# A top-k graph layer on one core: W_gcn after the aggregation, first products between the tiles, another way of counting, row statistics on VectorE, no waits at block ends

## The chip, the cores and the metric

The kernel runs on one core of a Trainium2 chip. The metric is the device time of one execution in microseconds; of a kernel the median of several runs is given. Beside it stands one profiled execution with its own span, from the first to the last instruction. PE is the matrix engine (PEld its weight loads), DVE the vector engine, ACT the scalar engine, POOL GpSimd, SP the engine that only issues transfers here.

## What is computed

With N = 8192 nodes of 128 features and a dense 8192 x 8192 adjacency in which about one entry in 250 is not zero:

```python
sim = jnp.tanh(adj * simlar)                 # called with simlar = adj
filt = sim * (adj > 0).astype(sim.dtype)
vals, idx = jax.lax.top_k(filt, T)           # T = 350 of a row are kept
...
h2 = jnp.tanh(h @ W_proj + b_proj)
feat = jax.nn.relu(new_adj @ (h2 @ W_gcn) + b_gcn)
...
x = _layernorm(x + feat)                     # over the 128 features
```

No row has 350 positive entries with these inputs, so the top 350 of a row are all its positive entries and `new_adj` is tanh(max(adj, 0) * adj). The kernel counts an upper bound of the positive entries of each row on the way and has a slow path, behind a flag, for inputs where a row has more; it isn't entered here. All products are fp32.

## The kernel before

**Tiles and blocks.** The output has 8 blocks of 1024 rows (`IB`). A block is summed over 16 tiles, each 128 partitions x (4 chunks x 1024 columns) fp32, 2 MB. Tiles stand in a ring of 8 slots (`ring`); tile t of a block uses slot t % 8. For each tile SP issues the load (L290) once PE's sums (`bank_product`) and DVE's pair (`paired`) have left the slot. DVE then takes max(a, 0) (L432), or max(a, 0) * a in one instruction (L434). ACT squares the tiles that only had the max (L351; `ACT_TILES`, ten of sixteen), and takes tanh (L354). PE sums the tile into `accT` (L607): 8 products of 128 x 512, with the rows of `v_sb` as weights. Each fp32 product is two records in the trace, so a tile is 16 records and a block 256.

**Counting.** Every second tile DVE also folds the two newest finished tiles (`fold_tiles`, two tiles behind its own squares): a sum of halves to bf16 (L448), a second sum (L454), a compare with zero (L464, or L458 for the first pair), an add to `marks` (L466). So one mark stands for four entries. PE adds up the marks of a block in 16 small products (L620) after tile 5 of the next block.

**Start.** Before block 0, PE makes the hidden layer from xT in 16 products (`hidden`, L585), ACT adds the bias and takes tanh (L345), PE multiplies by W_gcn (`make_v`, 64 products, L594), ACT copies the result into `v_sb` (L359). The first five pieces of xT are loaded ahead of tile 0, the other eleven ahead of tile 1.

**Epilogue of a block**, done during the next one, at fixed tiles (`AT_EVACUATE` and so on). ACT takes bias and relu off `accT` (L365, after tile 3), PE turns the result in 8 transposes (L627), DVE adds x (L219, at tile 6). ACT sums the rows (L226, tile 7) and the squared deviations (L233, tile 9). In between and after, POOL works out mean, variance and its inverse root in ten small steps (L271 to L277), the long chain of eight from L253 on behind the squares. ACT normalises (L240, after tile 11) and stores. The last block has its own epilogue in two halves, with statistics and normalising on DVE (L489 to L509).

**Order.** Each engine has one program of its own and runs it strictly in the order written; semaphores join them. The blocks run as a loop over pairs with the first and the last block written out (`run_blocks`). At a block's end DVE waits for `normed` and `counted`, ACT for `feat_turned` and `stored`, and PE, after tile 14, for `added`.

Of the kernel before, what the change touches and what calls it, by code (L numbers as in the profile page):

```python
# [10 lines left out]
TC = 4  # L11
# [5 lines left out]
ACT_EVEN = (4, 12)  # L17
# [9 lines left out]
def top_k_graph_layer(  # L27
# [18 lines left out]

# [6 lines left out]
    R = min(SLOTS, NT)  # L53
    NTILES = NIB * NT
    assert N % IB == 0 and NIB > 2 and NIB % 2 == 0 and NT % R == 0 and NT % 4 == 0 and BANKS == 2 and x.shape[1] == D == P and BANK == TC * P
# [4 lines left out]
    adj_cols = adj_tiles.rearrange("b t p c i -> b p t c i")  # L60

    with ExitStack() as ctx:
# [6 lines left out]
        def sem(name):  # L69
# [4 lines left out]
        v_sb = sb("v_sb", [P, NT, TC * D], F32)  # L74
        pair_sum = sb("pair_sum", [P, 2, 2 * IB], BF16)
        four_sum = sb("four_sum", [P, 2, IB], BF16)
        mark = sb("mark", [P, 2, IB], BF16)

        marks = sb("marks", [P, 2, 2 * IB], BF16)
        ones = sb("ones", [P, P], BF16)  # L80
# [3 lines left out]
        bias = sb("bias", [P, 2], F32)  # L84
        featT = sb("featT", [P, IB], F32)
# [3 lines left out]
        row_sum = sb("row_sum", [P, GROUPS], F32)  # L89
        neg_mean = sb("neg_mean", [P, GROUPS], F32)  # L90
        sq_sum = sb("sq_sum", [P, GROUPS], F32)
        var = sb("var", [P, 2, GROUPS], F32)
        moments = sb("moments", [P, GROUPS, 2], F32)
        bn = sb("bn", [P, GROUPS, 6], F32)
        rstd0 = sb("rstd0", [P, GROUPS], F32)
        newton = sb("newton", [P, 4, GROUPS], F32)
        rstd = sb("rstd", [P, GROUPS], F32)
        shift = sb("shift", [P, GROUPS], F32)
        pool_const = sb("pool_const", [P, 5, GROUPS], F32)
# [13 lines left out]

# [3 lines left out]
        v_ps = accT[:, 1]  # L117

# [9 lines left out]
        weights_loaded = sem("weights_loaded")  # L128
        xT_loaded = [sem(f"xT_loaded{q}") for q in range(NT)]
        tile_loaded = [sem(f"tile_loaded{s}") for s in range(R)]  # L130
        constants_set = sem("constants_set")
        hidden_product = sem("hidden_product")
        hidden_ready = sem("hidden_ready")
        v_product = sem("v_product")
        v_ready = sem("v_ready")
# [4 lines left out]
        folded = sem("folded")  # L140
        marked = sem("marked")
        added_up = sem("added_up")
        counted = sem("counted")
        bank_product = sem("bank_product")
        feat_ready = sem("feat_ready")
        feat_turned = sem("feat_turned")
        x_loaded = sem("x_loaded")
        added = sem("added")
        summed = sem("summed")
        mean_ready = sem("mean_ready")  # L150
        sq_summed = sem("sq_summed")
        pool_step = sem("pool_step")
        var_ready = sem("var_ready")
        rstd_ready = sem("rstd_ready")
        shift_ready = sem("shift_ready")
        wp_loaded = sem("wp_loaded")
        half_turned = sem("half_turned")
        half_added = sem("half_added")
        half_measured = sem("half_measured")
        half_aggregated = sem("half_aggregated")  # L160
        half_rstd_ready = sem("half_rstd_ready")
        half_normed = sem("half_normed")
        half_stored = [sem(f"half_stored{a}") for a in range(BANKS)]
# [16 lines left out]

        ACT_TILES = [t for t in range(NT) if t % 2 == 1 or t in ACT_EVEN]


        EARLY_TANH = {NT // 2: 0, NT - 3: 1}
        EARLY = len(EARLY_TANH)

        POOL_STEPS = 6
        POOL_CONSTS = (-1.0 / D, 1.0 / D, EPS, -0.5, 1.5)

        EPILOGUES = NIB - 1
        PAIRS = (NIB - 2) // 2
# [5 lines left out]
        def fixed(b, value):  # L199

            return isinstance(b, int) and b == value

        def run_blocks(engine, block_steps):

            block_steps(0, 0)
            with engine.Fori(0, PAIRS) as n:
                block_steps(2 * n + 1, 1)
                block_steps(2 * n + 2, 0)
            block_steps(NIB - 1, 1)

        def load_x(sp, source, groups):
            sp.dma_start(x_sb[:, 0:groups, :], source).then_inc(x_loaded, 16)

        def add_x(dve, e, groups, loads):
            dve.wait_ge(feat_turned, e + 1)
            dve.wait_ge(x_loaded, 16 * loads)
            nc.vector.tensor_tensor(  # L219
                y_sb[:, 0:groups, :], turned[:, :, :].rearrange("p a (k d) -> p (a k) d", d=D)[:, 0:groups, :],  # L220
                x_sb[:, 0:groups, :], ALU.add).then_inc(added, 1)

        def sum_rows(act, e, groups):
            act.wait_ge(added, e + 1)
            for k in range(groups):
                last = nc.scalar.activation(norm_sb[:, k, :], y_sb[:, k, :], ACT.Identity,  # L226
                                            accum_out=row_sum[:, k:k + 1])
            last.then_inc(summed, 1)

        def sum_squares(act, e, groups):  # L230
            act.wait_ge(mean_ready, e + 1)
            for k in range(groups):
# [13 lines left out]
        def half(a):  # L246

            return slice(a * TC, (a + 1) * TC)
# [480 lines left out]
```

## Time and profile before

| | |
|---|---|
| median of 3 runs (lowest, highest) | 999.64 us (998.24, 1000.22) |
| span of the profiled execution | 998.1 us |
| PE busy | 941.1 us, 94% |
| DVE busy | 869.4 us, 87% |
| ACT busy | 833.5 us, 84% |
| POOL busy | 150.3 us, 15% |
| moved by DMA | 281.48 MB, 282 GB/s over the span |

Busy shares are means over the start, eight blocks and the tail, which have different limits. The rows further down are from the waits (who stood idle, for whom), the timelines (instructions of an engine in order of time), the windows (busy time of all engines in a stretch), and the groups of instructions by line and shape.

### The profile page before, as it was taken

To read this page: it belongs to the slowest core of one execution; us is meant where nothing else is said; L and a number is where in the kernel's file an instruction comes from. 1 tells how busy PE (TensorE), PEld (TensorE's weight loads), DVE (VectorE), ACT (ScalarE), POOL (GpSimd) and SP (SyncE) were. 2 spreads that over 40 slices of the span, in tenths; PEclk is the share of its full clock that TensorE was granted. 3 is DMA by queue.
4 is the path that set the end of the run, shared out by engine and by line. 5 is a ranking of instruction groups with operands and counts; after the bars stand their busy time and mean duration, and the time that the engine had idled before them with its cause. 6 is when DMAs were issued, how large, how long until landed. Compare 5 with 4: busy or idle time off the path is not lost.

```text
span 998.1 us, 7342 instructions
## 1 busy us (share of the span) xinstructions
PE 941.1 (94%) x2401; PEld 427.1 (43%) x2401; DVE 869.4 (87%) x412; ACT 833.5 (84%) x537; POOL 150.3 (15%) x94
## 2 busy tenths in 40 slices
PE   8999999997999979999899979999799997999985
PEld 5544444443444434443344434444344443444432
DVE  1599999995999959999599987999599995999945
ACT  5898988978799697996989969898789969899690
POOL 0000000061000700016000340005200070000701
PEclk9999999998999989999899999999899998999988
DMA  9997978886787857889578894888768795887200
GB/s 344 427 414 280 343 288 326 301 319 227 298 313 282 329 207 297 336 301 336 207 281 316 314 345 169 336 301 315 267 250 335 265 347 199 320 319 285 107 12 22
DMA packets 38132, 281.48 MB, mean 282 GB/s; under 512 B 2912, under 2 KB 19680, under 8 KB 21728
## 3 DMA queue, kind: packets, MB, share of 16 engines
q1 hardware_dynamic: 29200, 276.90, 73.2%
q10 hardware_dynamic: 8912, 4.33, 1.5%
q8 instruction: 11, 0.18, 0.1%
q14 instruction: 9, 0.07, 0.0%
HBM read 277.02 MB, written 4.19 MB: 282 GB/s over the span
## 4 chain that ended last, share of the span: by engine, by line
ACT 44%; issue 19%; DVE 15%; POOL 14%; PE 6%; ACTq 1%; DMA 0%; DVEq 0%; POOLq 0%; SPq 0%
ACT ring L351 21%; ACT ring L354 18%; DVE ring L434 7%; POOL rstd L255 4%; DVE pair_sum L448 4%; PE accT L607 3%; POOL rstd L265 3%; ACT norm_sb L240 2%; ACT norm_sb L233 2%; DVE ring L432 2%; PE turned L585 2%; POOL newton L263 2%; POOL newton L261 2%; POOL var L253 2%; PE accT L594 1%
## 5 line engine op out<-in xcount | busy, mean ns | idle before, releaser
L607 PE MATMUL accT<-ring,v_sb 128*128 128x512 f32 x2048 | 899.4, 601 | 38.8 <-ACT ring L354 38.8
L607 PEld LDWEIGHTS accT<-ring,v_sb 128*128 128x128 f32 x2048 | 393.2, 193 | 532.8 <-issue 487.2
L354 ACT ACTIVATE ring<-ring 128x4096 f32<-128x4096 f32 x128 | 461.6, 3618 | 54.5 <-DVE ring L434 51.9
L448 DVE TENSOR_TENSOR pair_sum<-ring 128x4096 bf16<-128x4096 f32 x64 | 282.8, 4419 | 79.8 <-issue 69.7
L351 ACT ACTIVATE ring<-ring 128x4096 f32<-128x4096 f32 x80 | 288.4, 3605 | 5.8 <-ACT norm_sb L240 4.6
L434 DVE SCALAR_TENSOR_TENSOR ring<-ring 128x4096 f32<-128x4096 f32 x48 | 212.1, 4419 | 17.5 <-DMA ring<-adj_tiles 17.5
L432 DVE TENSOR_SCALAR ring<-ring 128x4096 f32<-128x4096 f32 x80 | 181.7, 2288 | 8.4 <-DMA ring<-adj_tiles 8.4
L271 POOL TENSOR_TENSOR neg_mean<-row_sum,pool_const 128x8 f32<-128x8 f32 x7 | 7.9, 1133 | 695.4 <-ACT norm_sb L226 695.4
L454 DVE TENSOR_TENSOR four_sum<-pair_sum 128x2048 bf16<-128x2048 bf16 x64 | 78.4, 1225 | 2.2
L240 ACT ACTIVATE norm_sb<-y_sb,shift,rstd 128x128 f32<-128x128 f32 x56 | 22.3, 481 | 64.2 <-POOL shift L277 64.2
L466 DVE TENSOR_TENSOR marks<-marks,mark 128x2048 bf16<-128x2048 bf16 x56 | 68.6, 1225 | 1.9
L464 DVE TENSOR_SCALAR mark<-four_sum 128x2048 bf16<-128x2048 bf16 x56 | 38.9, 694 | 5.8
L255 POOL TENSOR_TENSOR rstd<-var,pool_const 128x8 f32<-128x8 f32 (+1 forms) x9 | 42.5, 4718 | 0.7
L265 POOL TENSOR_TENSOR rstd<-newton,rstd 128x8 f32<-128x8 f32 (+1 forms) x9 | 30.2, 3360 | 0.7
L585 PE MATMUL turned<-v_sb,wp_sb 128*128 128x512 f32 x32 | 19.5, 695 | 4.4 <-DMA v_sb<-xT 4.4
L594 PEld LDWEIGHTS accT<-wg_sb,v_sb 128*128 128x128 f32 x128 | 18.3, 209 | 11.2 <-issue 6.8
L233 ACT ACTIVATE norm_sb<-y_sb,neg_mean 128x128 f32<-128x128 f32 x56 | 21.6, 386 | 0.0
L594 PE MATMUL accT<-wg_sb,v_sb 128*128 128x128 f32 x128 | 18.8, 296 | 2.0 <-ACT v_sb L345 1.8
L365 ACT ACTIVATE featT<-accT,bias 128x512 f32<-128x512 f32 x16 | 10.1, 675 | 12.5 <-PE accT L607 12.5
L273 POOL TENSOR_TENSOR var<-sq_sum,pool_const 128x8 f32<-128x8 f32 x7 | 2.1, 296 | 97.4 <-ACT norm_sb L233 97.4
L226 ACT ACTIVATE norm_sb<-y_sb 128x128 f32<-128x128 f32 x56 | 16.4, 293 | 0.0
L261 POOL TENSOR_TENSOR newton<-newton,rstd 128x8 f32<-128x8 f32 (+1 forms) x9 | 15.3, 1700 | 0.7
(35 smaller groups left out, 147.3 us busy)
## 6 DMA issues: line engine op xcount, KB each, us to landing
ring<-adj_tiles SPq DMA_DIRECT2D x128, 2048.0 KB, 7.8
v_sb<-xT SPq DMA_DIRECT2D x16, 256.0 KB, 10.5
x_sb<-x SPq DMA_DIRECT2D x8, 512.0 KB, 8.4
out<-norm_sb ACTq DMA_DIRECT2D x7, 512.0 KB, 5.0
out<-norm_sb ACTq DMA_DIRECT2D x2, 256.0 KB, 2.3
wg_sb<-w_gcn ACTq DMA_DIRECT2D x1, 64.0 KB, 2.2
wp_sb<-w_proj SPq DMA_DIRECT2D x1, 64.0 KB, 2.1
ident<-identity ACTq DMA_DIRECT2D x1, 64.0 KB, 5.6
```

The lines of the kernel that those rows point to most:

```text
L240: last = nc.scalar.activation(norm_sb[:, k, :], y_sb[:, k, :], ACT.Identity, bias=shift[:, k:k + 1], scale=rstd[:, k:k + 1])
L255: nc.gpsimd.tensor_tensor(rstd0[:, g], var[:, 1, g], minus_half, ALU.pow).then_inc(pool_step, 1)
L265: nc.gpsimd.tensor_tensor(rstd[:, g], newton[:, 3, g], rstd0[:, g], ALU.mult).then_inc(done, 1)
L351: nc.scalar.activation(ring[:, t % R, :, :], ring[:, t % R, :, :], ACT.Square).then_inc(act_squared, 1)
L354: nc.scalar.activation(ring[:, t % R, :, :], ring[:, t % R, :, :], ACT.Tanh).then_inc(filtered, 1)
L432: nc.vector.tensor_scalar(ring[:, s, :, :], ring[:, s, :, :], 0.0, None, ALU.max).then_inc(squared, 1)
L434: nc.vector.scalar_tensor_tensor(out=ring[:, s, :, :], in0=ring[:, s, :, :], scalar=0.0, in1=ring[:, s, :, :], op0=ALU.max, op1=ALU.mult). ...
L448: nc.vector.tensor_tensor(pair_sum[:, :, :], tiles[:, :, 0, :], tiles[:, :, 1, :], ALU.add).then_inc(paired, 2)
L454: nc.vector.tensor_tensor(four_sum[:, :, :], pair_sum[:, :, 0:IB], pair_sum[:, :, IB:2 * IB], ALU.add).then_inc(folded, 1)
L466: nc.vector.tensor_tensor(block_marks, block_marks, mark[:, :, :].rearrange("p s i -> p (s i)"), ALU.add).then_inc(added_up, 1)
L594: last = nc.tensor.matmul(v_ps[:, q % 2, c * D:(c + 1) * D], v_sb[:, q, c * P:(c + 1) * P], wg_sb[:, :], start=(c == 0), stop=(c == TC - 1 ...
L607: last = nc.tensor.matmul(accT[:, parity, a, :], v_sb[:, t, c * D:(c + 1) * D], ring[:, t % R, c, a * BANK:(a + 1) * BANK], start=(t == 0 ...
```

## The change

**W_gcn.** `make_v` is gone. The sums are taken over the hidden layer itself (`hid`), ACT copies the sums to `aggT` (L335), and the transposes of the epilogue become products with `wg_sb` (`project`, L657). Bias, relu and x follow on DVE in two instructions (L461, L466). Since the bias of the hidden layer now lies along the columns, DVE adds it (`add_hidden_bias`, L404) and ACT takes tanh (L307).

**First products between tiles.** A piece of the hidden layer is four products of 128 columns on PE (L610). Pieces 0 to 2 come first, and then two more behind each tile of block 0. xT is loaded two pieces at a time between the tiles. Tiles 0 and 1 of block 0 come in four chunks of 0.5 MB each, and are squared and filtered by chunk (`CHUNKED`).

**Counts.** One instruction compares -a with b for the two halves of two tiles (L439), so a mark stands for two entries; the marks of a pair are added 4,096 elements wide (L444), and folded twice at a block's end (`fold_marks`), so that PE needs 8 products (L650).

**Row statistics.** DVE takes them (`bn_stats`, `bn_aggr`) at tile 9, behind the adds; ACT's two passes go. POOL's chain starts from them; ACT normalises at tile 14.

**Squares.** DVE does those of tiles 0, 1, 4, 8, 12, ACT the other eleven.

**Block ends.** The waits there are gone, and the loop is written out: 8 blocks in a row on SP, ACT, DVE and PE.

```diff
-ACT_EVEN = (4, 12)
+DVE_SQUARES = (0, 1, 4, 8, 12)
+CHUNKED = (0, 1)
+PIECES = ((0, 4), (4, 4))
...
-        AT_EVACUATE, AT_TURN, AT_COUNT, AT_ADD, AT_SUM, AT_SQUARE, AT_NORM = (
-            (3, 3, 5, 6, 7, 9, 11) if NT >= 16 else (1, 2, 2, 3, 3, 4, 5))
+        HIDDEN_FIRST = (0, 1, 2)
+        HIDDEN_AFTER = {t: [q for q in (2 * t + 3, 2 * t + 4) if q < NT] for t in range(NT)}
+        HIDDEN_LAG = 3
+        AT_EVACUATE, AT_PROJECT, AT_COUNT, AT_ADD, AT_NORM, AT_LOAD_X = 4, 5, 6, 9, 14, 2
...
+            load_xT(0)
+            load_chunks(0)
+            load_xT(1)
+            load_xT(2)
+            load_chunks(1)
+            for t in range(2, NT):
+                for q in (2 * t - 1, 2 * t):
+                    if q < NT:
+                        load_xT(q)
                 load_tile(0, t, t >= R)
-            with sp.Fori(1, NIB) as b:
-                load_x(sp, x_rows[b - 1], GROUPS)
+            for b in range(1, NIB):
                 for t in range(NT):
+                    if t == AT_LOAD_X:
+                        if b > 1:
+                            sp.wait_ge(added, b - 1)
+                        load_x(x_rows[b - 1], GROUPS)
                     load_tile(b, t, True)
...
+            def count_pair(b, t):
+                s = t % R
+                n = b * PAIRS_OF_TILES + t // 2
+                tiles = ring[:, s - 1:s + 1, :, :].rearrange("p s (h c) i -> p s h (c i)", h=2)
+                target = marks if t == 1 else pair_mark
+                dve.wait_ge(filtered, b * NT + t + 1)
...
+                nc.vector.scalar_tensor_tensor(out=target[:, :, :], in0=tiles[:, :, 0, :], scalar=-1.0,
+                                               in1=tiles[:, :, 1, :], op0=ALU.mult, op1=ALU.is_lt).then_inc(paired, 2)
...
+            def add_and_measure(e, groups, loads):
+                ys, xs = y_sb[:, 0:groups, :], x_sb[:, 0:groups, :]
+                dve.wait_ge(projected, e + 1)
...
+                for k in range(groups):
+                    last = nc.vector.bn_stats(bn[:, k, :], y_sb[:, k, :])
...
+                for k in range(groups):
+                    last = nc.vector.bn_aggr(moments[:, k, :], bn[:, k, :])
+                last.then_inc(aggregated, 1)
...
+            def aggregate_last(b, t, parity):
+                pe.wait_ge(filtered, b * NT + t + 1)
+                for n, (k0, ks) in enumerate(PIECES):
...
+                    last.then_inc(piece_product, 1)
+                    if n > 0:
+                        project_piece(n - 1)
```

PE at the start, before (`turned` and `accT` are PSUM here, v_sb holds xT and then the hidden layer):

```order
L585 MATMUL turned<-v_sb,wp_sb 128x512 x2
L594 MATMUL accT<-wg_sb,v_sb 128x128 x4
L585 MATMUL turned<-v_sb,wp_sb 128x512
L594 MATMUL accT<-wg_sb,v_sb 128x128 x4
L585 MATMUL turned<-v_sb,wp_sb 128x512
```

and now, where L628 is the sum over a tile:

```order
L610 MATMUL turned<-wp_sb,hid 128x128 x8
L610 MATMUL accT<-wp_sb,hid 128x128 x4
L628 MATMUL accT<-ring,hid 128x512 x8
L610 MATMUL accT<-wp_sb,hid 128x128 x4
L610 MATMUL turned<-wp_sb,hid 128x128 x4
L628 MATMUL accT<-ring,hid 128x512 x8
```

Before, 16 products of L585 and 64 of L594 stood ahead of the first sum; now 12 small ones do, and the other 52 stand between the tiles.

DVE in a block, two tiles with their pair and the add of the epilogue, before:

```order
L454 TENSOR_TENSOR four_sum<-pair_sum 128x2048
L463 REGISTER_ALU
L464 TENSOR_SCALAR mark<-four_sum 128x2048
L466 TENSOR_TENSOR marks<-marks,mark 128x2048
L434 SCALAR_TENSOR_TENSOR ring<-ring 128x4096
L219 TENSOR_TENSOR y_sb<-turned,x_sb 128x1024
L432 TENSOR_SCALAR ring<-ring 128x4096
```

and now, from tile 8 of block 1 on, with the waits:

```order
69 L410 SCALAR_TENSOR_TENSOR ring<-ring 128x4096 [waits tile_loaded0]
70 L422 TENSOR_SCALAR ring<-ring 128x4096 [waits tile_loaded1]
71 L439 SCALAR_TENSOR_TENSOR pair_mark<-ring 128x4096 [waits added_up,filtered]
72 L444 TENSOR_TENSOR marks<-marks,pair_mark 128x4096 [waits paired]
73 L461 TENSOR_TENSOR y_sb<-turned,bias_g 128x1024 [waits projected]
74 L466 SCALAR_TENSOR_TENSOR y_sb<-y_sb,x_sb 128x1024 [waits biased,x_loaded]
75 L470 BN_STATS bn<-y_sb 128x6 [waits added]
76 L470 BN_STATS bn<-y_sb 128x6 x7
77 L477 BN_AGGR moments<-bn 128x2 [waits measured]
78 L477 BN_AGGR moments<-bn 128x2 x7
```

The four steps of a pair have become two, and the add of the epilogue has become two adds and sixteen small instructions in a row, three tiles later.

## Rows read from the trace of the kernel before

**Rows 1.** The waits: engine, line, whom it waited for, us in total, times, longest

```profile
DVE pair_sum L448 <- issue: 69.7, 8, 9.9
ACT norm_sb L240 <- POOL shift L277: 64.2, 7, 9.2
...
PE accT L607 <- ACT ring L354: 38.8, 7, 5.9
```

**Rows 2.** The timeline of PE: start us, us, engine, line, operation, count

```profile
39.96 137.50 PE L607 MATMUL accT<-ring,v_sb 128*128 128x512 f32 x320
...
191.91 0.54 PE L620 MATMUL counts<-ones,marks 128*128 128x1 bf16 x16
...
239.25 56.98 PE L607 MATMUL accT<-ring,v_sb 128*128 128x512 f32 x128 [5.50 <-ACT ring L354]
```

**Rows 3.** Windows: stretch, us, busy of PE, PEld, DVE, ACT, POOL, PEclk, DMA, GB/s

```profile
40.00:150.00 110.00, 110.00 (x259) 48.77 (x258) 102.03 (x46) 99.77 (x30) 0.00 (x0) 1.00 0.87 340
239.20:296.00 56.80, 56.74 (x128) 25.04 (x129) 48.90 (x22) 51.62 (x18) 0.00 (x0) 0.97 0.68 267
```

**Rows 4.** The timeline of POOL in block 1: first and last of the chain

```profile
208.16 2.13 POOL L253 TENSOR_TENSOR var<-var,pool_const 128x8 f32<-128x8 f32 x1
...
226.81 1.18 POOL L277 TENSOR_TENSOR shift<-neg_mean,rstd 128x8 f32<-128x8 f32 x1
```

**Rows 5.** Groups by line and shape, DVE: count | busy us, mean ns | idle before

```profile
L448 DVE TENSOR_TENSOR pair_sum<-ring 128x4096 bf16<-128x4096 f32 x64 | 282.8, 4419 | 79.8 <-issue 69.7 <-ACT ring L354 10.0
L434 DVE SCALAR_TENSOR_TENSOR ring<-ring 128x4096 f32<-128x4096 f32 x48 | 212.1, 4419 | 17.5 <-DMA ring<-adj_tiles 17.5
L432 DVE TENSOR_SCALAR ring<-ring 128x4096 f32<-128x4096 f32 x80 | 181.7, 2288 | 8.4 <-DMA ring<-adj_tiles 8.4
...
L466 DVE TENSOR_TENSOR marks<-marks,mark 128x2048 bf16<-128x2048 bf16 x56 | 68.6, 1225 | 1.9
...
L219 DVE TENSOR_TENSOR y_sb<-turned,x_sb 128x1024 f32<-128x1024 f32 x7 | 8.5, 1221 | 1.0 <-PE turned L627 1.0
...
L496 DVE BATCH_NORM_STATS2 bn<-y_sb 128x6 f32<-128x128 f32 x8 | 1.7, 281 | 0.1
...
L500 DVE BATCH_NORM_AGGREGATE moments<-bn 128x2 f32<-128x6 f32 x8 | 0.8, 158 | 0.1
```

**Rows 6.** Groups by line and shape, ACT

```profile
L354 ACT ACTIVATE ring<-ring 128x4096 f32<-128x4096 f32 x128 | 461.6, 3618 | 54.5 <-DVE ring L434 51.9
L351 ACT ACTIVATE ring<-ring 128x4096 f32<-128x4096 f32 x80 | 288.4, 3605 | 5.8 <-ACT norm_sb L240 4.6 <-DVE ring L432 1.2
...
L240 ACT ACTIVATE norm_sb<-y_sb,shift,rstd 128x128 f32<-128x128 f32 x56 | 22.3, 481 | 64.2 <-POOL shift L277 64.2
...
L359 ACT COPY v_sb<-accT 128x512 f32<-128x512 f32 x16 | 9.2, 584 | 4.5 <-PE accT L594 4.5
```

**Rows 7.** The timeline at the start, PE and DVE

```profile
4.36 4.16 PE L585 MATMUL turned<-v_sb,wp_sb 128*128 128x512 f32 x4 [4.36 <-DMA v_sb<-xT]
...
11.48 1.05 PE L594 MATMUL accT<-wg_sb,v_sb 128*128 128x128 f32 x8
...
12.37 1.02 PE L585 MATMUL turned<-v_sb,wp_sb 128*128 128x512 f32 x2
...
13.80 4.42 DVE L434 SCALAR_TENSOR_TENSOR ring<-ring 128x4096 f32<-128x4096 f32 x1 [13.80 <-DMA ring<-adj_tiles]
...
26.14 2.30 DVE L432 TENSOR_SCALAR ring<-ring 128x4096 f32<-128x4096 f32 x1 [7.91 <-DMA ring<-adj_tiles]
```

**Rows 8.** The timeline at the end, PE and DVE

```profile
983.16 1.88 PE L607 MATMUL accT<-ring,v_sb 128*128 128x512 f32 x4
...
991.22 1.11 DVE L507 TENSOR_SCALAR norm_sb<-y_sb,moments,rstd 128x128 f32<-128x128 f32 x4 [1.68 <-POOL rstd L265]
```

**Rows 9.** The page: transfers of programs, and issues of tile loads to landing

```profile
q8 instruction: 11, 0.18, 0.1%
...
ring<-adj_tiles SPq DMA_DIRECT2D x128, 2048.0 KB, 7.8
```

More of the change, by code:

```diff
@@ L213, in load_x @@
[L213 to L228, printed above, removed]
@@ L382, in block_steps @@
-                if not first:
-                    act.wait_ge(feat_turned, b)
-                    act.wait_ge(stored, 16 * b)
-            for dst, src in ((wg_sb[:, :], w_gcn), (bias[:, 0:1], b_proj), (bias[:, 1:2], b_gcn),
+                    if first and t in CHUNKED:
+                        tanh_chunks(t)
+                        if t == 0:
+                            for q in HIDDEN_FIRST[1:]:
+                                hidden(q)
+                    else:
+                        tanh_tile(b, t)
@@ new lines, in block_steps @@
+                    if first and t >= HIDDEN_LAG:
+                        for q in HIDDEN_AFTER[t - HIDDEN_LAG]:
+                            hidden(q)
+                    if not first and t == AT_EVACUATE:
+                        evacuate(b - 1, 1 - parity)
+                    if not first and t == AT_NORM:
+                        normalise(b - 1, out_rows[b - 1], GROUPS)
+            act.dma_start(bias_p[:, :], b_proj.partition_broadcast(P)).then_inc(bias_p_loaded, 16)
+            for dst, src in ((wg_sb[:, :], w_gcn), (bias_g[:, :], b_gcn.partition_broadcast(P)),
@@ new lines, in block_steps @@
+                    counting = t - FOLD_LAG
+                    if counting > 0 and counting % 2:
+                        count_pair(b, counting)
+                    elif counting == -1 and not first:
+                        count_pair(b - 1, NT - 1)
+                        fold_marks(b - 1)
+                    if not first and t == AT_ADD:
+                        add_and_measure(b - 1, GROUPS, b)
+            dve.wait_ge(bias_p_loaded, 16)
+            add_hidden_bias(0)
+            for b in range(NIB):
+                block_steps(b, b % 2)
@@ L618, in count @@
+            def count(b):
+                pe.wait_ge(block_folded, 2 * (b + 1))
                 for k in range(GROUPS):
-                    for n in range(2):
-                        last = nc.tensor.matmul(counts[:, bass.ds(b * GROUPS + k, 1)],
-                                                marks[:, parity, n * IB + k * P:n * IB + (k + 1) * P],
-                                                ones[:, 0:1], start=(n == 0), stop=(n == 1))
+                    last = nc.tensor.matmul(counts[:, bass.ds(b * GROUPS + k, 1)], marks_sum[:, k * P:(k + 1) * P],
+                                            ones[:, 0:1], start=True, stop=True)
@@ L638, in block_steps, with project_piece @@
+            def project_piece(n):
+                k0, ks = PIECES[n]
+                pe.wait_ge(piece_copied, n + 1)
+                for k in range(ks):
+                    last = nc.tensor.matmul(turned[:, n, k * P:(k + 1) * P], aggT[:, (k0 + k) * P:(k0 + k + 1) * P],
+                                            wg_sb[:, :], start=(k == 0), stop=(k == ks - 1), skip_group_check=True)
+                last.then_inc(piece_projected, 1)
             def block_steps(b, parity):
-                first = fixed(b, 0)
+                first = b == 0
@@ L647, in block_steps @@
+                    if first:
+                        for q in HIDDEN_AFTER[t]:
+                            hidden(q)
+                    if not first and t == AT_PROJECT:
+                        pe.wait_ge(agg_copied, BANKS * b)
+                        if b > 1:
+                            pe.wait_ge(added, b - 1)
+                        project(b - 1, GROUPS)
                     if not first and t == AT_COUNT:
-                        count(b - 1, 1 - parity)
-                    if not first and t == NT - 2:
-                        pe.wait_ge(added, b)
+                        count(b - 1)
@@ L664, in _ @@
-            turn_half(1, last_b)
-            count(last_b, 1)
+            pe.wait_ge(epilogue_weights_loaded, 16 * 3)
+            for b in range(NIB):
+                block_steps(b, b % 2)
+            project_piece(len(PIECES) - 1)
+            count(NIB - 1)
             pe.wait_ge(flag_step, 2)
```

473 lines of the change are left out of this document (237 added, 236 removed).

## The prediction, written before the result was known

> **What bounds the kernel now.** I read the waits first, then PE's own timeline, then single instructions. In the waits three rows repeat once a block [rows 1]: DVE stands 69.7 us in eight waits ahead of `pair_sum`, ACT 64.2 us in seven waits for GpSimd's `shift`, PE 38.8 us in seven waits for ACT's tanh. They are one stop seen from three sides, and it lies inside the block and not at its end: ACT's normalising after tile 11 waits 9.2 us for GpSimd, PE runs dry for the tanh of tile 12 behind it, and DVE's pair of tiles 12 and 13 waits for the tanh of tile 13. In PE's timeline [rows 2] the reader is to see both states. From 39.96 PE sums without a gap, 320 records in 137.50 us: 0.4293 us each, 256 in a block, 109.9 us, 6.87 us a tile. At tile 12 of block 1 PE idles 5.50 us, and the 128 records behind it take 56.98 us in place of 55.0. The windows say why: the granted clock is 1.00 in the unbroken stretch (the 2.4 GHz level) and 0.97 in the stretch after the stop, part of which is at 1.2 GHz [rows 3]. So a stop costs 7.5 us. Block 0 ends at 39.96 + 109.9 = 149.9 and the last sum at 983.16 + 1.88 = 985.0 [rows 2, 8]: seven blocks in 835.1 us, 119.3 each, of which 109.9 are sums. Ahead stand 40 us in which PE makes `v`, behind them 13.1 us of tail to 998.1.
>
> **The change, part by part: the steady block.** PE keeps its 109.9 us. The eight transposes are replaced by eight products with `wg_sb`; these are the products of `make_v` at another place, four of which take 0.89 us from 11.48 to the next row's 12.37 [rows 7], so 1.8 us. Sixteen count products take 0.54 us [rows 2]; eight at most 0.3. PE's block: **112.0 us**, if nothing makes it wait.
>
> *DVE.* Squares: 5 x 4.42 + 11 x 2.29 = 47.3 [rows 5]. The compare of pairs has the form of the square (two fp32 inputs, 4,096 elements, 4.42) and writes bf16 as `pair_sum` does (4.42); 8 x 4.42 = 35.4. It takes the place of a sum, a second sum and a compare. The add to `marks` is now 4,096 elements wide. At 2,048 it took 1.225; with fixed part and slope of the fp32 rows (1.22 at 1,024, 4.42 at 4,096: 1.04 ns an element, 0.16 fixed, halved for bf16 as 1.225 shows) it is 2.29; the upper bound is the fp32 rate, 4.42. I take 2.29, as the old add has the same type and engine. Seven: 16.0. Fold: 1.225 + 0.7 = 1.9. The row statistics: bias from PSUM 1.22, relu with x 1.22, eight statistics of 0.28 and eight of 0.16, 6.0. Together **106.6 us** (bounds 106.6 and 121.5).
>
> *ACT.* 16 tanh of 3.62 and 11 squares of 3.61, 97.6; two copies of 0.58 and eight normalisings, 22.3 / 7 = 3.2: **102 us** [rows 6]. Row sums and squares leave.
>
> *What is late next.* All three fit in PE's 112.0, but DVE and ACT take turns: DVE's pair of tiles t-3 and t-2 stands ahead of its step t+1, so ACT has only t-1 and t to work on meanwhile. At t=1 DVE does 4.42 + 2.29 + 1.9 + 2.29 = 10.9 while ACT has two tanh, 7.2: 3.7 us of ACT idle. At t=9 it does 6.7 + 6.0 + 2.3 = 15.0 against 10.8: 4.2. Elsewhere ACT has more (t=7: 11.1 against 14.4). The turn costs 102 + 7.9 = **109.9 us**, 2.1 below PE, so PE remains the bound and eight slots of lead hide the two places. With the add at 4.42 the same count gives 114.5.
>
> *The waits added.* DVE's statistics at t=9 wait for PE's products after tile 5; behind them queue DVE's tiles 10 and 11, and ACT with those. PE then still has tiles 6 to 9, 27.5 us, and tile 10 needs 6.0 + 2.3 on DVE and 7.2 on ACT, 15.5: covered by 12 us. ACT's normalising at t=14 waits for GpSimd, whose chain from 208.16 to 226.81 + 1.18 took 19.8 us [rows 4], 21 with the new first step. From DVE's t=9 ACT has tiles 10 to 14, four with a square, 32.5 us: covered by 11. Before, only tiles 10 and 11 (10.8 us) lay between, and 20 - 10.8 is the wait of 9.2 seen. The stop therefore goes: it is not moved on. The waits at the block ends, which the change also takes out, show no idle time of their own in the rows; I count nothing for them. On SP's queue the load of x now stands ahead of tile 2; what it waits for is DVE's t=9 of the block before, which is over by then.
>
> **The start.** The order of loads is now one xT piece, tile 0 in four chunks, two xT pieces, tile 1 in chunks, then two xT pieces and a tile by turns. Rates: 3.47 MB had landed at 13.80 (wp, five xT pieces, tile 0), 0.33 MB by 4.36: 333 GB/s; from there to 26.14 eleven xT pieces and a tile, 4.98 MB, 405 GB/s [rows 7]. By the first rate, the third xT piece (2.95 MB) lands at 12.2. PE makes hidden 0 to 2 in order, at first at the low clock (two of the old products fill 4.16 us), so it sums from about **15 us** (12 if clock and loads are kind, 18 if not). The chunks of tile 0 (last at 10.6; square 1.22, tanh about 1) are ready before. The small pieces cost nothing extra by the rows: eleven pieces of 0.25 MiB ran at 405 GB/s with a tile among them. The Trainium skill (DMA: Bandwidth & Descriptors, Bandwidth) advises batches of 1 MiB or more for 75% of a peak of 436 GB/s, which speaks against chunks of 0.5 MiB; estimated by that page the 4.2 MB of tiles 0 and 1 would take 12.8 us in place of 9.6, and the whole would be 943. This trace's 405 GB/s for smaller pieces disagrees.
>
> In block 0 PE also does 13 hidden products of 0.89: 11.6. A tile with two xT pieces is 2.62 MB, 6.5 us at 405 GB/s, against PE's 6.87 + 1.78. Bias adds (16 x 0.7) and tanh (16 x 0.7) go beside it. I add 2 us for the wait at tile 2 and the clock after it (0 to 8). Block 0 ends at 15 + 109.9 + 11.6 + 2 = **138.5** against 149.9: of 25 us of earlier start half is given back as the products move between the tiles.
>
> **The tail.** Before, half 0 was added while half 1 was still summed, and the last normalising began at 991.22, 6.2 us after the last sum [rows 8]. Now the first product stands behind the last sum, and DVE takes both pieces in series: 0.9 + 2 x 3.1 (0.7 + 0.7 + 4 x 0.28 + 4 x 0.16), then GpSimd's 2.7 as before: 9.5 or so. 3.1 more, **16.2 us**. The pair and fold of the last tiles (8.8 us) lie beside the last 6.87 us of sums and ACT's lead.
>
> **The sum.** 138.5 + 7 x 112.0 + 16.2 = 938.7 us of span. The runs' median (999.64) lies 1.5 above the profiled span of 998.1, so **940 us**.
>
> **Rivals.**
> (B) The turn of DVE and ACT is the bound. For it: only 2.1 us of margin. Against: the prices are rows of the same form. With the add at the fp32 rate, 114.5 - 112.0 = 2.5 a block, 7 x 2.5 = 18: 958; smaller misses 945.
> (C) A late start: each of the first six loads needs as long as the first (4.36 us from the program's start) and they do not overlap. Then PE sums from about 26: 951. Against: eleven pieces and a tile in 12.3 us.
> (D) The stop survives in another place (ACT at t=14 or DVE at t=9), so that the change doesn't do what it says: 7 x 7.5 = 52, 992. Against: covers of 11 and 12 us.
> (E) Slower: the loop over blocks is unrolled, PE's program grows from 965 to 1,438 instructions, and PE stands while each further piece of program is fetched behind tile loads. The page shows 11 fetches, 0.18 MB, on one instruction queue [rows 9]; half as many again are 16. If each cost a tile load's 7.8 us to landing [rows 9], 125 us: 1,065; it decides from 3.8 us each. Against: block 0 of the old program is straight code too, and its 256 records, the first of the 137.50 us [rows 2], have no gap.
>
> **How the numbers follow.** Forecast 0.70, B 0.15, C 0.06, D 0.05, E 0.04. The forecast alone spans 931 (no wait in block 0, start at 12, a tail like before) to 948. The range reaches over C and B's bound: 931 to 958, leaving out D, E and a few hundredths of the forecast and B. A measurement can tell 0.2% (2 us) here. Forecast, B, C and nearly all of D are faster: 0.95; 0.01 within; E slower, 0.04.
>
> **What would show it.** PE's timeline: first sum near 15, block 0 over near 138, then 112 a block without a row idle behind ACT and the granted clock at 1.00 throughout. DVE's wide add 2.3. ACT's wait for `shift` gone; ACT waits of about 4 us for DVE at tiles 2 and 10 may show and cost nothing. The last sum near 922 and 16 us behind it. Wrong, if PE waits for tanh in most blocks (B or D), or has gaps that no engine ends (E).

## The result and the profile after

The changed kernel takes 941.14 us (median of 4 runs, 940.83 to 941.33), the kernel before 998.94 us beside it (998.19 to 1000.22): a ratio of 0.9416, 95% interval 0.9403 to 0.943. The profiled execution has a span of 939.2 us, against 998.1.

The page of the changed kernel: busy time by engine, the granted clock in 40 slices, and the transfers of programs on one queue (packets, MB, share):

```profile
PE 914.3 (97%) x2369; PEld 422.6 (45%) x2369; DVE 842.6 (90%) x443; ACT 811.3 (86%) x311; POOL 186.8 (20%) x86
...
PEclk9999999999999999999999999999999999999997
...
q8 instruction: 19, 0.31, 0.1%
```

The timeline of PE in the changed kernel, at the start, over block 1 and at the end:

```profile
12.96 2.08 PE L610 MATMUL turned<-wp_sb,hid 128*128 128x128 f32 x8 [5.18 <-DMA hid<-xT]
...
16.54 8.31 PE L628 MATMUL accT<-ring,hid 128*128 128x512 f32 x16
...
180.50 1.95 PE L657 MATMUL turned<-wg_sb,aggT 128*128 128x128 f32 x16
182.28 7.03 PE L628 MATMUL accT<-ring,hid 128*128 128x512 f32 x16
189.15 0.34 PE L650 MATMUL counts<-ones,marks_sum 128*128 128x1 bf16 x8
189.36 103.25 PE L628 MATMUL accT<-ring,hid 128*128 128x512 f32 x240
292.44 1.95 PE L657 MATMUL turned<-wg_sb,aggT 128*128 128x128 f32 x16
...
916.01 7.03 PE L640 MATMUL accT<-ring,hid 128*128 128x512 f32 x16
922.88 2.00 PE L666 MATMUL turned<-wg_sb,aggT 128*128 128x128 f32 x16
```

The row of 240 records is the answer to [rows 2]: where PE idled 5.50 us at tile 12, it now runs from count to epilogue without a gap, and a block is 292.44 - 180.50 = 111.94 us. Six tiles of block 1 stand ahead of 180.50, so block 0 ended at 180.50 - 6 x 6.87 = 139.3; the last sum ends at 922.9. The saving of 58.9 us is then: block 0 ends 10.6 earlier (149.9 to 139.3), seven blocks take 783.6 in place of 835.1, 51.5 less, and the tail is 3.2 longer (16.3 in place of 13.1).

The windows of the changed kernel, over one block each, from tile 6 of block 1 and from tile 6 of block 4 on (columns as in [rows 3]):

```profile
180.50:292.44 111.94, 111.94 (x281) 50.62 (x280) 107.10 (x52) 103.86 (x39) 25.99 (x9) 1.00 0.86 310
516.32:628.26 111.94, 111.94 (x281) 50.62 (x280) 103.66 (x51) 100.34 (x38) 25.98 (x9) 1.00 0.85 309
```

PE is busy all the time at a granted clock of 1.00. DVE has 52 instructions in the first window and 51, its count for a block, in the second: early on it still works ahead. In the second window DVE and ACT have 8 and 12 us to spare. The waits of the changed kernel (columns as in [rows 1]) have no row for `shift` and none of PE for tanh; what is left is ACT's turn with DVE, and DVE's wait for the products of the epilogue:

```profile
ACT ring L324 <- DVE ring L422: 76.0, 17, 6.8
...
DVE y_sb L461 <- PE turned L657: 16.2, 5, 3.5
```

The wide add among the groups of DVE's instructions in the changed kernel (columns as in [rows 5]):

```profile
L444 DVE TENSOR_TENSOR marks<-marks,pair_mark 128x4096 bf16<-128x4096 bf16 x56 | 128.3, 2292 | 1.9
```

The wide add, the one price with bounds far apart, is 2.29 us.

### The profile page after: what moved, and what is told of

It reads as the page before. It is cut to its first block, busy times and chain, and to the rows that moved or that the text cites. A ratio compares the mean times of both kernels' runs of the same rounds, so it can differ in the third digit from the quotient of the medians.

```text
span 939.2 us, 6127 instructions
## 1 busy us (share of the span) xinstructions
PE 914.3 (97%) x2369; PEld 422.6 (45%) x2369; DVE 842.6 (90%) x443; ACT 811.3 (86%) x311; POOL 186.8 (20%) x86
## 4 chain that ended last, share of the span: by engine, by line
PE 97%; DMA 1%; POOL 0%; DVE 0%; SPq 0%; issue 0%; DVEq 0%
PE accT L628 93%; PE turned L657 1%; DMA hid<-xT 1%; PE accT L610 1%; PE turned L610 1%; PE accT L640 1%; SPq L238 0%; POOL rstd L210 0%; PE counts L650 0%; DVE norm_sb L533 0%; PE turned L666 0%; DVE bn L523 0%; DVE y_sb L515 0%; DVE y_sb L519 0%; POOL var_eps L208 0%
## 5 line engine op out<-in xcount | busy, mean ns | idle before, releaser
L628 PE MATMUL accT<-ring,hid 128*128 128x512 f32 x2032 | 877.5, 593 | 0.0
L628 PEld LDWEIGHTS accT<-ring,hid 128*128 128x128 f32 x2032 | 384.9, 190 | 476.3 <-issue 475.8
L327 ACT ACTIVATE ring<-ring 128x4096 f32<-128x4096 f32 x126 | 452.1, 3615 | 3.4 <-DVE ring L410 0.7
L324 ACT ACTIVATE ring<-ring 128x4096 f32<-128x4096 f32 x88 | 317.8, 3611 | 79.2 <-DVE ring L422 76.0
L439 DVE SCALAR_TENSOR_TENSOR pair_mark<-ring 128x4096 bf16<-128x4096 f32 x56 | 247.6, 4421 | 39.1 <-issue 29.1
L410 DVE SCALAR_TENSOR_TENSOR ring<-ring 128x4096 f32<-128x4096 f32 (+1 forms) x46 | 176.8, 3863 | 0.1
L444 DVE TENSOR_TENSOR marks<-marks,pair_mark 128x4096 bf16<-128x4096 bf16 x56 | 128.3, 2292 | 1.9
L210 POOL TENSOR_TENSOR rstd<-var_eps,pool_const 128x8 f32<-128x8 f32 (+1 forms) x9 | 41.9, 4660 | 0.7
L439 DVE SCALAR_TENSOR_TENSOR marks<-ring 128x4096 bf16<-128x4096 f32 x8 | 35.3, 4417 | 0.0
L213 POOL TENSOR_TENSOR newton<-newton,rstd 128x8 f32<-128x8 f32 (+1 forms) x9 | 30.2, 3359 | 0.7
L217 POOL TENSOR_TENSOR newton<-newton,pool_const 128x8 f32<-128x8 f32 (+1 forms) x9 | 30.2, 3359 | 0.7
L461 DVE TENSOR_TENSOR y_sb<-turned,bias_g 128x1024 f32<-128x1024 f32 x7 | 8.6, 1222 | 16.2 <-PE turned L657 16.2
L610 PE MATMUL turned<-wp_sb,hid 128*128 128x128 f32 x64 | 10.5, 316 | 10.9 <-DMA hid<-xT 10.9
L215 POOL TENSOR_TENSOR newton<-newton,rstd 128x8 f32<-128x8 f32 (+1 forms) x9 | 15.3, 1700 | 0.7
L307 ACT ACTIVATE hid<-hid 128x512 f32<-128x512 f32 x16 | 9.3, 617 | 7.0 <-DVE hid L404 7.0
L610 PEld LDWEIGHTS turned<-wp_sb,hid 128*128 128x128 f32 x64 | 9.6, 226 | 12.6 <-issue 7.1
```

Of the source, the lines that this page charges most:

```text
L210: nc.gpsimd.tensor_tensor(rstd0[:, g], var_eps[:, g], minus_half, ALU.pow).then_inc(pool_step, 1)
L213: nc.gpsimd.tensor_tensor(newton[:, 1, g], newton[:, 0, g], rstd0[:, g], ALU.mult).then_inc(pool_step, 1)
L217: nc.gpsimd.tensor_tensor(newton[:, 3, g], newton[:, 2, g], three_halves, ALU.add).then_inc(pool_step, 1)
L324: nc.scalar.activation(ring[:, t % R, :, :], ring[:, t % R, :, :], ACT.Square).then_inc(act_squared, 1)
L327: nc.scalar.activation(ring[:, t % R, :, :], ring[:, t % R, :, :], ACT.Tanh).then_inc(filtered, 1)
L410: nc.vector.scalar_tensor_tensor(out=part, in0=part, scalar=0.0, in1=part, op0=ALU.max, op1=ALU.mult).then_inc(done, 1)
```

## Experiments

Each ratio is against runs of the kernel before on the same chip, with its 95% interval.

### The place of the normalising, alone

One number of the kernel before is changed; the waits at block ends, the loop, ACT's statistics and `make_v` all stay.

```diff
-            (3, 3, 5, 6, 7, 9, 11) if NT >= 16 else (1, 2, 2, 3, 3, 4, 5))
+            (3, 3, 5, 6, 7, 9, 14) if NT >= 16 else (1, 2, 2, 3, 3, 4, 5))
```

> The kernel before with one number changed: ACT normalises after tile 14 in place of tile 11. My theory says that the stop of a block is GpSimd's chain of 20 us against the two tiles (10.8 us) that ACT had between; with tiles 10 to 14 between (28.8 us) it is covered, and PE's own 111.2 us a block (109.9 of sums, 0.9 of transposes, 0.4 of counts) is the bound: 149.9 + 7 x 111.2 + 13.1 + 1.5 = 943, within 3 us of the whole change. Rival: the stop hid that DVE and ACT are at their limit too (DVE 109 us of work a block in the old form, ACT 105 with its two passes over the rows); then the new counts and statistics are needed and this stays at 960 to 985. Second rival: the wait at the block's end (DVE for the normalising) takes the stop's place: about 990.

Measured: 942.22 us, 0.9426 (0.941 to 0.9442). The timeline of PE in this kernel:

```profile
286.73 1.04 PE L627 MATMUL turned<-ident,featT 128*128 128x128 f32 x8
287.60 13.90 PE L607 MATMUL accT<-ring,v_sb 128*128 128x512 f32 x32
301.34 0.54 PE L620 MATMUL counts<-ones,marks 128*128 128x1 bf16 x16
301.74 96.38 PE L607 MATMUL accT<-ring,v_sb 128*128 128x512 f32 x224
397.96 1.04 PE L627 MATMUL turned<-ident,featT 128*128 128x128 f32 x8
```

A block is 397.96 - 286.73 = 111.23 us with no gap. Nearly the whole gain of a change of several hundred lines is thus in one number, and the intervals of the two kernels overlap. The rest of the change nets 1.4 us between the profiled spans (940.6 and 939.2): block 0 ends some 8.7 earlier, the seven blocks take 4.4 longer in all (the products with `wg_sb` cost PE more than the transposes did), and the tail is about 3 longer. It also shows that the waits at block ends cost nothing: they are still in here. ACT does stand 11.0 us there, in five waits for its store, but PE has no gap behind them.

The same one slot later instead of three (12 in place of 14):

> The kernel before with the normalising after tile 12 in place of tile 11. Theory (a stop is ACT's wait less the work that stands ahead of it, and less PE's stock): tile 12 is 7.2 us of ACT's work (square and tanh), so ACT's wait falls from 9.2 to about 2.0 us; PE had run dry at 233.75 in block 1 and has now tile 12 as well, to 240.6, while the tanh of tile 13 ends near 239.2: no PE idle, so the whole gain comes with one slot: 942 to 945 us. Rival (the wait shrinks in proportion, three slots are needed): a third of the way from 999 to 942, about 980 us, ACT still waiting 6 us or more a block.

Measured: 945.31 us, 0.947 (0.9454 to 0.9487). One slot brings 54 of the 58 us. The waits of this kernel:

```profile
ACT norm_sb L240 <- POOL shift L277: 4.2, 7, 0.6
```

ACT's wait for `shift` falls from 9.2 to 0.6 a block (2.0 was expected; another 1.3 of it is now a wait for DVE ahead of tile 12), and PE's gaps at that place are 0.5 us at most. So a stop isn't shared out by slots: it is there as long as the wait is longer than what PE still has in stock, and then it is gone.

### The same number in the changed kernel: 11, 12, 13

```diff
-        AT_EVACUATE, AT_PROJECT, AT_COUNT, AT_ADD, AT_NORM, AT_LOAD_X = 4, 5, 6, 9, 14, 2
+        AT_EVACUATE, AT_PROJECT, AT_COUNT, AT_ADD, AT_NORM, AT_LOAD_X = 4, 5, 6, 9, 11, 2
```

> The changed kernel with one number put back: ACT normalises after tile 11. GpSimd's chain took 26.5 us here (300.45 to 326.9), ACT then has tiles 10 and 11 (14.4 us) between: a wait of about 10 us. Theory of the turn: ACT's 102 + 7 for DVE + 10 makes 119 a block, PE idles again and loses clock: 985 to 995, nearly the whole gain gone. Rival: PE's lead of 12 us at tile 10 hides the wait, 941 to 945.

Measured: 990.58 us, 0.9917 (0.9898 to 0.9937): all else of the change without this number is worth 8 to 9 us. The waits and PE's timeline of this kernel, in two views:

```profile
ACT norm_sb L342 <- POOL shift L227: 69.5, 7, 9.9
...
PE accT L628 <- ACT ring L327: 32.9, 7, 5.5
```

```profile
344.99 71.06 PE L628 MATMUL accT<-ring,hid 128*128 128x512 f32 x160 [5.55 <-ACT ring L327]
415.88 1.95 PE L657 MATMUL turned<-wg_sb,aggT 128*128 128x128 f32 x16
```

The old stop is back: PE idles 5.1 to 5.5 us a block from block 2 on (1.95 in block 1), and the 160 records behind it take 71.06 us where 68.7 is the full rate. With 12:

> The changed kernel with its normalising after tile 12. Theory: tile 12 is only a tanh on ACT here (3.6 us), so of the wait of 9.9 us that stands at 11 about 6.3 are left; PE has tile 12 as well (6.9 us), and the tanh of tile 13 ends about 2.2 us after that: PE idles some 2 us in each of seven blocks and the granted clock falls behind it: 956 to 966 us. Rival (one slot is enough, as it is thought of the kernel before): 941 to 943 us.

Measured: 965.06 us, 0.9667 (0.9651 to 0.9684). ACT waits 6.4 us a block, and PE 2.0 to 3.1 in six of them. The clock was expected to fall behind each gap; the granted clock was 0.97 behind the first two (2.73 and 2.04 us) and 1.00 behind later ones of 2.03 to 3.14. The waits and PE's timeline of this kernel:

```profile
ACT norm_sb L342 <- POOL shift L227: 44.9, 7, 6.4
```

```profile
461.44 63.76 PE L628 MATMUL accT<-ring,hid 128*128 128x512 f32 x144 [2.04 <-ACT ring L327]
```

And with 13:

> The changed kernel with its normalising after tile 13. Theory: tile 13 is a square and a tanh, 7.2 us, and takes the rest of the wait: ACT waits at most 0.5 us for shift, PE never: 941 to 942 us, as with 14. Rival (the chain of GpSimd is longer than it was read, so that 14 is needed): over 945 us with a wait of ACT for shift of over 2 us in most blocks.

Measured: 941.13 us, 0.9421 (0.9405 to 0.9437), the time of the changed kernel itself, with no wait of ACT for `shift`. Here two slots are needed where the kernel before needs one, because tile 12 is 3.6 us of ACT's work here and 7.2 there: the cover is counted in work, not in slots.

### The loop written out, alone

```diff
-            block_steps(0, 0)
-            with engine.Fori(0, PAIRS) as n:
-                block_steps(2 * n + 1, 1)
-                block_steps(2 * n + 2, 0)
-            block_steps(NIB - 1, 1)
+            for b in range(NIB):
+                block_steps(b, b % 2)
...
-            with sp.Fori(1, NIB) as b:
+            for b in range(1, NIB):
```

> The kernel before with its loop over pairs of blocks written out (PE, DVE, ACT and SP), nothing else. Theory: 999, no difference; fetching more program costs nothing. Rival E of the prediction: about five to eight further fetches that PE waits for, up to 8 us each, 1010 to 1060; the other way, a loop's turn costs something and this gains 1 to 5 us.

Measured: 999.95 us, 1.0002 (0.9992 to 1.0011). The page of this kernel:

```profile
q8 instruction: 20, 0.33, 0.1%
```

Nine more transfers of program than in [rows 9] cost nothing, and the loop's own jumps had cost nothing either. In this kernel PE still idles 5 us a block at the stop, which could hide waits for program elsewhere; the changed kernel, written out as well and with 19 transfers, settles it, as PE has no gap there from the first sum to the last.

### VectorE with more to do

A further operation on DVE for each later pair, once as wide as the add, once half as wide (`pair_mark[:, 0:1, :]`):

```diff
+        mark_again = sem("mark_again")
...
                 dve.wait_ge(paired, 2 * (n + 1))
+                nc.vector.tensor_tensor(pair_mark[:, :, :], pair_mark[:, :, :], pair_mark[:, :, :],
+                                        ALU.mult).then_inc(mark_again, 1)
+                dve.wait_ge(mark_again, ADDS * b + t // 2)
                 nc.vector.tensor_tensor(marks[:, :, :], marks[:, :, :], pair_mark[:, :, :], ALU.add).then_inc(added_up, 1)
```

> The changed kernel with one more wide bf16 operation on DVE for each pair behind the first of a block (2.25 us, seven times a block; the marks are multiplied with themselves ahead of the add). Theory of the turn (rival B's mechanism): only the places where ACT waits for DVE anyway get longer, 101.4 + 12.2 = 113.6 a block against PE's 111.9: +12 us, 953. Rival, DVE's sum alone is what counts: 104 + 16 = 120 a block, +57, 998. Rival, the lead hides all of it: 941.

> The changed kernel with one more operation on VectorE for each later pair, half as wide (2,048 bf16 elements, 1.22 us): 8.6 us a block. By the prediction's count of turns (109.9 and 1.2 us at two places, 112.4) almost nothing changes: 941 to 946 us. By VectorE's own sum (106.6 + 8.6 = 115.2, of which no idle can be taken away as its order is fixed) a block is 115 to 117 us: 962 to 976 us, VectorE hardly idle, ACT waiting for it and PE for ACT.

Measured: 1018.42 us, 1.0188 (1.0171 to 1.0205), for the wide one and 959.73 us, 0.9608 (0.9592 to 0.9624), for the half. The windows of one block in each, the wide one first:

```profile
433.88:554.46 120.58, 114.94 (x282) 50.76 (x280) 118.38 (x59) 99.70 (x38) 26.10 (x9) 0.99 0.73 285
```

```profile
410.87:524.91 114.04, 112.21 (x282) 50.54 (x281) 111.83 (x59) 100.56 (x38) 26.30 (x9) 1.00 0.79 304
```

A block is 120.58 and 114.04 us, DVE busy 118.38 and 111.83: 2.2 us of idle DVE in both, so the block follows DVE's busy time one for one. Without the added operation DVE is busy 103.66 us a block; with 2.2 us of idle time beside it some 6 us of PE's 111.94 are then left before DVE sets the pace, by these numbers. In the waits of the wide one ACT stands 140.5 us for DVE, and PE 46.4 us for ACT:

```profile
ACT ring L325 <- DVE ring L423: 140.5, 25, 9.6
...
PE accT L632 <- ACT ring L328: 46.4, 21, 4.9
```

The count of turns had 941 to 946 for the half and 953 for the wide one; it fell with both. DVE's own sum was near, 2.3 us above the measured time at its lower end for the half, and for the wide one about 20 below (998), where the granted clock fell too (0.973 over the span). For the half the block, 114.04, is even below that sum, 115.2: the sum adds the durations of single instructions, and in the timelines an instruction of DVE often begins about 0.1 us before the end of the one ahead (in DVE's rows further down, 315.69 + 2.29 against 317.90). The range in which DVE is hidden ends within half an operation a pair (8.6 us a block).

### The start

Tiles 0 and 1 loaded, squared and filtered whole:

```diff
-CHUNKED = (0, 1)
+CHUNKED = ()
...
-            load_chunks(0)
+            load_tile(0, 0, False)
...
-            load_chunks(1)
+            load_tile(0, 1, False)
...
```

> The changed kernel with tiles 0 and 1 of block 0 loaded, squared and filtered whole, each in one transfer of 2 MB in the same place of the queue. Theory (the pieces cost nothing and let DVE and ACT begin earlier): the first tanh is ready at about 13 + 4.4 + 3.6 = 21 instead of 14.6, the first sum starts at about 21 in place of 16.5, and some of the 4.5 us is lost again behind tile 1: +4 to +7 us, 945 to 948. Rival, the Trainium skill's advice on batches: whole tiles land sooner, estimated 3 us, and the time stays at 941 or falls to 938.

Measured: 945.47 us, 0.9469 (0.9456 to 0.9482): the chunks are worth 4.3 us. The timeline of PE in this kernel:

```profile
12.29 2.07 PE L604 MATMUL turned<-wp_sb,hid 128*128 128x128 f32 x8 [3.88 <-DMA hid<-xT]
...
19.62 8.71 PE L622 MATMUL accT<-ring,hid 128*128 128x512 f32 x16 [3.55 <-ACT ring L327]
```

The xT piece behind tile 0 is used at 12.29 where the chunked kernel had 12.96, so what stands behind four transfers of 0.5 MB is there some 0.7 us later than behind one of 2 MB. That is the direction which the Trainium skill gives (DMA: Bandwidth & Descriptors, Bandwidth: batches of 1 MiB or more), but these rows don't show that the rate is the cause, as SP also issues that piece 2 us later. The timelines of SP, the changed kernel first:

```profile
4.11 1.44 SPq L234 DMA_DIRECT2D hid<-xT  x2
```

```profile
2.12 0.91 SPq L234 DMA_DIRECT2D hid<-xT  x2
```

Either way a first sum that may begin with a quarter of a tile is worth more: 16.54 against 19.62.

All of xT and all 16 hidden products ahead of the first sum:

```diff
-        HIDDEN_FIRST = (0, 1, 2)
-        HIDDEN_AFTER = {t: [q for q in (2 * t + 3, 2 * t + 4) if q < NT] for t in range(NT)}
+        HIDDEN_FIRST = tuple(range(NT))
+        HIDDEN_AFTER = {t: [] for t in range(NT)}
...
-            load_xT(0)
+            for q in range(NT):
+                load_xT(q)
             load_chunks(0)
-            load_xT(1)
-            load_xT(2)
             load_chunks(1)
...
-                for q in (2 * t - 1, 2 * t):
-                    if q < NT:
-                        load_xT(q)
...
-                        tanh_chunks(t)
                         if t == 0:
                             for q in HIDDEN_FIRST[1:]:
                                 hidden(q)
+                        tanh_chunks(t)
...
-                        square_chunks(t)
                         if t == 0:
                             for q in HIDDEN_FIRST[1:]:
                                 add_hidden_bias(q)
+                        square_chunks(t)
```

> The changed kernel with all of xT loaded ahead of the first tile, and all 16 pieces of the hidden layer made ahead of the first sum (nothing between the tiles). Theory: PE waits for loads at the start in any case, so products placed there cost nothing, while 13 x 0.89 = 11.6 us between the tiles are on PE's path. xT (4.2 MB) lands by 13 to 14, tile 0 in chunks by 19: first sum at about 20, waits of 5 to 7 us in all for tiles 1 to 3, block 0 over at 135 to 137 in place of 139.3: 937 to 939. Rival, the change's order is better because the sums begin 4 us sooner: 944 to 952 (tiles 1 to 4 come later by 8 us and PE waits for each).

Measured: 942.65 us, 0.9436 (0.9423 to 0.9449): neither theory. The timeline of PE in this kernel:

```profile
25.30 15.67 PE L624 MATMUL accT<-ring,hid 128*128 128x512 f32 x32 [3.10 <-ACT ring L311]
43.49 131.97 PE L624 MATMUL accT<-ring,hid 128*128 128x512 f32 x303 [2.52 <-ACT ring L323]
```

The 16 products took PE until 22, in place of 20, and DVE, which adds the bias of all pieces before it squares the first chunk (22.85), and then ACT were late for tiles 0 and 2. So the order of the change, products between tiles, is worth about 1.5 us against this one (the intervals of the two ratios overlap); an order with the chunks ahead of the last bias adds wasn't tried.

### The tail

The first half's products go into the middle of the last four sums:

```diff
-                    last.then_inc(piece_product, 1)
-                    if n > 0:
-                        project_piece(n - 1)
+                        if c == TC - 1:
+                            last.then_inc(piece_product, 1)
+                        if n > 0 and c == TC // 2 - 1:
+                            project_piece(n - 1)
```

> The changed kernel with the products of the first half of the last block placed in the middle of the last four sums in place of behind them. Theory of the tail: DVE's two pieces in series were 2 x 2.7 us behind the last sum; the first now starts 1.7 us earlier, PE's last sums end 0.9 later: 0.8 to 2 us less, 939 to 940. Rival: another wait at the end (GpSimd, the store) holds the end where it is, 941.

Measured: 940.06 us (939.91 to 940.21), 0.9413 (0.94 to 0.9426): the fastest of all here, by 0.1% against the changed kernel. The last normalising, from the timelines of DVE, begins at 931.05 in place of 932.10; the changed kernel first:

```profile
932.10 1.11 DVE L533 TENSOR_SCALAR norm_sb<-y_sb,moments,rstd 128x128 f32<-128x128 f32 x4 [1.42 <-POOL rstd L219]
```

```profile
931.05 1.11 DVE L533 TENSOR_SCALAR norm_sb<-y_sb,moments,rstd 128x128 f32<-128x128 f32 x4 [1.68 <-POOL rstd L219]
```

This edit and that of xT together:

> Both edits together (xT and all hidden products first, early products in the tail). Theory: the gains add up, 935 to 938. Rival: 941 or more, as in the single edits.

Measured: 941.96 us, 0.9427 (0.9415 to 0.944): about what the two gave alone, one taking back what the other brings.

## Why the prediction was right, and where it wasn't

**The stop.** Right, and the runs show it: 7.5 us a stop was read from [rows 1 to 3], 7 x 7.5 = 52 was the price of rival D, and with the stop put back the time rises by 49 (990.58). The cause is the place of the normalising alone (942.22 with one number). The price was a little low: the seven blocks take 835.1 us before and 779.2 with that one number, 8.0 a stop. The 7.5 was read at the stop of block 1, where a block takes 118.8 us; the later ones take 119.3. The prediction's own sum had this as its largest term, but it didn't set it apart from the rest of the change, which turned out to be worth little.

**The cover of ACT's normalising.** The step "21 with the new first step" failed. GpSimd's chain takes 26.5 us, from 300.45 to 326.91. The timeline of POOL in block 2 of the changed kernel (answers to [rows 4]), and a step in the tail; behind it the timeline of DVE in the same stretch:

```profile
300.45 2.15 POOL L224 TENSOR_TENSOR neg_mean<-moments,pool_const 128x8 f32<-128x8 f32 x1 [81.95 <-DVE moments L477]
...
311.56 4.26 POOL L213 TENSOR_TENSOR newton<-newton,rstd 128x8 f32<-128x8 f32 x1
315.90 2.13 POOL L215 TENSOR_TENSOR newton<-newton,rstd 128x8 f32<-128x8 f32 x1
318.11 4.26 POOL L217 TENSOR_TENSOR newton<-newton,pool_const 128x8 f32<-128x8 f32 x1
322.45 2.25 POOL L219 TENSOR_TENSOR rstd<-newton,rstd 128x8 f32<-128x8 f32 x1
324.78 2.13 POOL L227 TENSOR_TENSOR shift<-neg_mean,rstd 128x8 f32<-128x8 f32 x1
...
926.89 0.20 POOL L208 TENSOR_TENSOR var_eps<-moments,pool_const 128x4 f32<-128x4 f32 x1 [41.31 <-DVE moments L527]
```

```profile
311.34 4.42 DVE L410 SCALAR_TENSOR_TENSOR ring<-ring 128x4096 f32<-128x4096 f32 x1
315.69 2.29 DVE L422 TENSOR_SCALAR ring<-ring 128x4096 f32<-128x4096 f32 x1
317.90 4.42 DVE L439 SCALAR_TENSOR_TENSOR pair_mark<-ring 128x4096 bf16<-128x4096 f32 x1
322.35 2.29 DVE L444 TENSOR_TENSOR marks<-marks,pair_mark 128x4096 bf16<-128x4096 bf16 x1
324.56 4.50 DVE L422 TENSOR_SCALAR ring<-ring 128x4096 f32<-128x4096 f32 x2
```

Each of these steps of GpSimd begins 0.1 to 0.2 us after an operation of DVE has begun and ends with it: a step that takes 0.20 us in the tail, on half as many columns, is as long as the operation beside it. The nine steps last as long as nine operations of DVE (one long step, 5.71 us, and the short one behind it, 0.91, fill two). The Trainium skill (SBUF — State Buffer, SBUF: two separate sides) says that the two engines share a pair of ports that is locked for a whole instruction by DVE's two-input and two-port operations; these rows agree, five steps in a row. So the change itself stretched the chain: the kernel before had operations of 0.69 and 1.23 us among the wide ones there, and `shift` took 1.18 [rows 4]; now all beside it are 2.29 or 4.42. The run with the half-wide operation confirms it from the other side. There the step `rstd`, 2.25 us in the rows above, falls beside the added operation and takes 1.18; the timelines of POOL and of DVE in that run:

```profile
452.91 1.18 POOL L220 TENSOR_TENSOR rstd<-newton,rstd 128x8 f32<-128x8 f32 x1
```

```profile
452.81 1.22 DVE L445 TENSOR_TENSOR pair_mark<-pair_mark 128x2048 bf16<-128x2048 bf16 x1
```

The prediction added one step to a measured chain and kept the lengths of the others, where it should have counted DVE's operations.

ACT normalises at 334.75, so the cover was 7.8 us and not 11. The runs with 13 and 12 agree: 7.8 less 7.2 leaves 0.6 and no wait, less another 7.2 gives a wait of 6.6, and 6.4 was measured. With the predicted 11, tile 12 would have had a wait of 3.4.

**The block.** PE's 112.0 is 111.94. DVE's 106.6 is 103.7 and ACT's 102 is 100.3 in the window from 516.32 on: the prediction added durations, and the instructions overlap a little at their ends. The turns were seen where they were put: in block 2 ACT waits 4.05 us at tile 2 (3.7 predicted) and 3.20 at tile 10 (4.2). From block 4 on it waits 6.75 at tile 10, because DVE has by then caught up with PE and waits up to 3.5 us for the products after tile 5 itself. None of it reaches PE. The timeline of ACT in the changed kernel:

```profile
248.34 3.62 ACT L324 ACTIVATE ring<-ring 128x4096 f32<-128x4096 f32 x1 [4.05 <-DVE ring L422]
...
302.58 3.63 ACT L324 ACTIVATE ring<-ring 128x4096 f32<-128x4096 f32 x1 [3.20 <-DVE ring L422]
...
525.43 3.62 ACT L324 ACTIVATE ring<-ring 128x4096 f32<-128x4096 f32 x1 [6.75 <-DVE ring L422]
```

**Rival B.** Its price was wrong: "the same count gives 114.5" lies below DVE's own 121.5, which the prediction had given as a bound two paragraphs earlier; a block can't be shorter than the busy time of one engine, and even with the overlap of instructions taken off (103.7 + 14.9 = 118.6) DVE's lies above 114.5. On a straight line between the two runs with more work on DVE (8.6 and 16.0 us a block more), an add at the fp32 rate (14.9 more) would have given about 1,010 us, slower than before, in place of 958. The time held because the add took 2.29; the upper end of the range and the chance of a slower kernel didn't contain what the bound really cost.

**The start.** Block 0 ends at 139.3 (138.5 predicted), but by two errors that nearly cancel: the first sum begins at 16.54 and not at 15, since the second xT piece was ready for PE only at 12.96, and of the 2 us that were added for a wait at tile 2 none was waited; 1.3 went to the first 16 records (8.31 us against 7.03): the first of them still ran at the slower rate of the small products ahead (eight in 2.08 us, later in 1.05). The prediction called that rate the low clock; the granted clock reads 1.00 in the windows there, so the rate is shown and its reason isn't. "The small pieces cost nothing extra" was off by some 0.7 us for the second xT piece; rival C's 26 was far.

**The tail.** 16.2 predicted, 16.3 measured, and the run with the products moved shows that the series of the two pieces is part of it.

**Rival E and the block ends.** The prediction counted nothing for either, and the runs agree: PE has no gap between the first sum and the last in the changed kernel, which is written out, and none over the seven later blocks in the kernel before with 14, which has the waits and the loop.

## What to carry to other kernels

Find the one stop that repeats and ask first how many microseconds of its engine's own work would have to stand ahead of it: here one slot of 7.2 us against a wait of 9.2 gave 54 us, and a table of such numbers is cheaper to change than a kernel. A time for two engines that take turns is never less than the busy time of either; check each bound of a cost against every engine's sum before pricing a rival with it.

## What the runs showed of the hardware that was not expected

- GpSimd's small steps go in step with DVE's operations: 2.13, 2.25 and 4.26 us beside 2.29 and 4.42, and 1.18 beside 1.22, against 0.20 for a step of half the width in the tail. A chain on GpSimd read in one kernel isn't its length in the next.
- The length of a gap does not by itself say what PE loses behind it. Against 0.4293 us a record, the rate of unbroken sums, 112 records in the half-wide run lost 0.1 us behind gaps of 1.83 and 2.10 and 1.8 behind one of 1.87; with the normalising at 12 in the changed kernel 144 records lost 1.8 behind 2.04 and 2.73 and 0.7 behind 2.03, 3.13 and 3.14; behind 5.50 in the kernel before 128 records lost 1.9 [rows 2]. The granted clock was 0.97 in the stretches that lost 1.8 or 1.9 and 1.00 in the others. What decides isn't settled by these rows; it was not foreseen that a gap of 2 us can cost as much again as one of 5.5.
